# Quantised attentions: the turn of the probabilities by transposing DMAs of widened 8-bit levels, weights loaded in pieces

## The diff under test

In both quantised attentions the multiplication by the reciprocal sum now writes unsigned 8-bit levels into a tile of its own, with the clip at 255 in the same instruction. ScalarE copies these levels to bf16 (`convert`), and a transposing DMA from SyncE's queue writes them, turned, to where `weigh` reads (`turn`). PE's transposes of these units and the two `turned` steps are gone, and so are the PSUM banks that they filled. The float32 tile of a unit is free once the levels are written; level tiles and bf16 tiles rotate two deep. The bf16 tiles lie in the space of the last layer's weights, so these are loaded after the last turn. The weights of `geglu`, `sa`, `swiglu`, `mh` and `drive` are loaded in 17 pieces, each placed behind a turn in the planner's graph (pieces of 512 KB), in the same queue. The table `LATER` has new values throughout, so the order of all tasks changes.

```diff
+TURNED = 2.6
 LATER = {
...
-ARRIVE = {"a1": 10.0, "a2": 18.0, "ca": 22.0, "geglu": 34.0, "sa": 38.0, "swiglu": 51.0, "mh": 55.0, "drive": 100.0}
+ARRIVE = {"a1": 10.0, "a2": 18.0, "ca": 22.0}
+LATER_CHUNKS = {"geglu": 6, "sa": 2, "swiglu": 6, "mh": 2, "drive": 1, "late": 1}
+LANDS = {"geglu": 4.0, "sa": 4.0, "swiglu": 4.0, "mh": 4.0, "drive": 4.0, "late": 8.0}
...
-                e = work.add("tensor", "turn", a, (u, i), p, 0.9, *e,
-                             fills=[(("t", a.name, u, i, p), 2, (evacuate, "turned", a, (u, i), p))])
-                turned[2 * u + i] = e
-                evacuated.append(work.add(evacuate, "turned", a, (u, i), p, 1.25, e, v))
+                before = [("sync", "turn", a, divmod(n - 2, 2), p)] if n >= 2 else []
+                e = work.add("scalar", "convert", a, (u, i), p, 1.15 if a.self_attn else 0.8, *e, *before)
+                landed.append(work.add("sync", "turn", a, (u, i), p, 0.15, e, v, lag=TURNED))
...
+        def levels(u, i, p):
+            n = (2 * u + i) % 2
+            return vs_flat[p][:, 256 * n:256 * n + 256].bitcast(U8)
+
+        def staged(u, i, p):
+            n = 2 * p + (2 * u + i) % 2
+            return w3[:, 512 * n:512 * n + 512].bitcast(BF16)
...
+                    def turn(a, part, p):
+                        u, i = part
+                        ft, tile = a.units[u]
+                        if not u and not i:
+                            eng.wait_ge(*(v_ready_v.at((a.name, p)) if a is A1 else banks.at(("o", A1.name, 0, p))))
+                        eng.wait_ge(*converted.at((a.name, u, i, p)))
+                        out = ptb(ft, p)[:, 8 * i:8 * i + 8, tile * P:(tile + 1) * P] if a is A1 else ptb2(p)[:, 16 * ft + 8 * i:16 * ft + 8 * i + 8, :]
+                        eng.dma_start_transpose(out=out, in_=staged(u, i, p)).then_inc(*turned_in[p][i].next((a.name, u, i, p)))
...
-                    def turn(a, part, p):
-                        u, i = part
-                        key = ("t", a.name, u, i, p)
-                        ready(key, ...)
-                        e, out = e_part(a, u, i, p), banks.pair(key)
-                        for n in range(8):
-                            mm = eng.transpose(out[0:a.kp, n // 4, n % 4 * P:(n % 4 + 1) * P], e[:, n * a.kp:(n + 1) * a.kp], ident[:, :])
-                        mm.then_inc(*banks.filled(key))
...
                         for h in range(2):
-                            e = e_part(a, u, i, p)[:, h * TOKENS:(h + 1) * TOKENS]
-                            ins = eng.tensor_scalar(e, e, rsum[:, r, h:h + 1], MAGIC, ALU.mult, ALU.add)
+                            cut = slice(h * TOKENS, (h + 1) * TOKENS)
+                            ins = eng.tensor_scalar(levels(u, i, p)[:, cut], e_part(a, u, i, p)[:, cut], rsum[:, r, h:h + 1], 255.0, ALU.mult, ALU.min)
                         ins.then_inc(*probs_ready_v.next((a.name, u, i, p)))
-
-                    def turned(a, part, p):
-                        ...
-                        eng.tensor_scalar(ptb(ft, p)[:, 8 * i:8 * i + 8, tile * P:(tile + 1) * P],
-                                          banks.pair(key).rearrange("p b (n q) -> p (b n) q", q=P), -MAGIC, 255.0, ALU.add, ALU.min) \
-                            .then_inc(*banks.released(key, turned_v, (a.name, u, i, p)))
...
-                        eng.tensor_scalar(e, e, 255.0, MAGIC, ALU.min, ALU.add).then_inc(*norm_step.next(("up", a.name, u, i, p)))
+                        eng.tensor_scalar(levels(u, i, p)[:, 0:8 * CTX], e, 255.0, None, ALU.min).then_inc(*norm_step.next(("up", a.name, u, i, p)))
...
-                    def turned(a, part, p):
-                        ...
-                        eng.activation(ptb2(p)[0:CTX, 16 * ft + 8 * i:16 * ft + 8 * i + 8, :],
-                                       banks.pair(key)[0:CTX].rearrange("p b (n q) -> p (b n) q", q=P), ACT.Identity, bias=magic[0:CTX, 1:2]) \
+                    def convert(a, part, p):
+                        ...
+                        if a is A1:
+                            ins = eng.activation(staged(u, i, p), levels(u, i, p), ACT.Copy)
+                        else:
+                            ins = eng.activation(tiles(staged(u, i, p), 8)[:, :, 0:CTX], tiles(levels(u, i, p)[:, 0:8 * CTX], 8), ACT.Copy)
+                        ins.then_inc(*converted.next(key))
```

More of the change, by code:

```diff
@@ L9 @@
 BF16 = mybir.dt.bfloat16
+U8 = mybir.dt.uint8
 X = mybir.AxisListType.X
@@ L78 @@
[L78 to L82, removed]
@@ L98 @@
[L98 to L102, removed]
+    "clock lag None": 2.14, "clock load x": 0.52, "clock weights a1": -0.01, "pool b_bias lnq": 0.55,
@@ new lines @@
+    "pool spread a2": -2.31, "pool state None": -1.37, "scalar b_drive None": -2.08, "scalar b_exps ca": 2.21,
+    "scalar b_exps ca late": 0.6, "scalar b_exps mh": -0.32, "scalar b_exps mh late": -0.1, "scalar b_hidden swiglu": 2.16,
+    "scalar b_norm ca_n": 2.48, "scalar b_norm ca_n late": 3.47, "scalar b_norm lnq": 1.98, "scalar b_norm lnu": 2.57,
+    "scalar b_norm mlp_n": 2.61, "scalar b_normalise ca_n": 1.42, "scalar b_normalise ca_n late": -0.27,
+    "scalar b_normalise mlp_n": 0.81, "scalar b_queries ca": -0.99, "scalar b_queries ca late": 1.92,
@@ new lines @@
+    "scalar b_queries mh": 1.91, "scalar b_squares ca_n": 2.62, "scalar b_squares ca_n late": -3.54,
+    "scalar b_squares mlp_n": 1.64, "scalar context_keys a2": -1.76, "scalar context_keys ca": 0.79,
+    "scalar context_keys mh": 1.34, "scalar context_values a2": -1.56, "scalar context_values ca": -0.61,
+    "scalar convert a2": 0.39, "scalar exp_table None": 0.55, "scalar exps a1": 0.37, "scalar exps a2": 0.29,
+    "scalar exps sa": -0.25, "scalar exps3 None": 2.31, "scalar hidden geglu": 1.17, "scalar keys a1": 0.02,
@@ new lines @@
+    "scalar keys sa": -0.34, "scalar norm ln1": 1.85, "scalar norm ln2": -0.2, "scalar norm lnc": 0.71,
+    "scalar norm sa_n": 2.18, "scalar outputs a1": 0.36, "scalar outputs a2": 0.66, "scalar outputs3 None": 2.57,
+    "scalar queries a1": -0.06, "scalar queries a2": -0.46, "scalar queries sa": 0.01, "scalar queries3 None": 0.19,
+    "scalar squares sa_n": 0.29, "scalar values ca": -0.71, "scalar values sa": 1, "sync chunk drive": -0.15,
+    "sync chunk geglu": 0.12, "sync chunk late": 1.72, "sync chunk mh": -0.65, "sync chunk swiglu": -0.93,
@@ new lines @@
+    "tensor b_queries mh": -0.2, "tensor b_scores ca": 1.19, "tensor b_scores ca late": -2.2, "tensor b_scores mh late": -2.35,
+    "tensor b_scores_t ca": 0.91, "tensor b_scores_t ca late": -0.86, "tensor b_turn_max ca": -2.96,
+    "tensor b_turn_max ca late": -1.94, "tensor b_turn_max mh": -0.01, "tensor b_turn_max mh late": 0.01,
+    "tensor b_weigh ca": 0.36, "tensor b_weigh ca late": 0.76, "tensor b_weigh mh late": -0.09, "tensor compose None": 2.02,
+    "tensor compose3 None": 0.36, "tensor context_keys a2": 2.81, "tensor context_keys ca": 3.19,
@@ new lines @@
+    "tensor context_keys mh": -0.14, "tensor context_values a2": -0.75, "tensor context_values ca": 1.26,
+    "tensor context_values mh": 1.81, "tensor down geglu": -0.42, "tensor hidden geglu": 0.04, "tensor keys a1": -1.47,
+    "tensor keys sa": -0.86, "tensor kv None": 0.31, "tensor norm ln1": -0.16, "tensor norm ln2": 0.74, "tensor norm ln3": 0.11,
+    "tensor norm lnc": -2.43, "tensor out a1": 0.8, "tensor out a2": 0.53, "tensor out3 None": 2.54,
+    "tensor preload None": 0.12, "tensor queries a1": -1.25, "tensor queries a2": 1.06, "tensor queries sa": 1,
@@ new lines @@
+    "tensor queries3 None": 0.24, "tensor residual3 None": 0.36, "tensor residual_out None": 0.48, "tensor scores a1": 1.18,
+    "tensor scores a2": -0.15, "tensor scores sa": 0.11, "tensor scores3 None": -3.69, "tensor scores_t sa": 0.89,
+    "tensor turn3 None": 0.22, "tensor turn_max sa": 0.95, "tensor values sa": 1.15, "tensor weigh a1": 1.06,
+    "tensor weigh a2": 0.37, "tensor weigh sa": 1.51, "tensor weigh3 None": -7.02, "vector b_hidden swiglu late": 0.84,
+    "vector b_maxima ca": 2.69, "vector b_maxima ca late": 3.31, "vector b_maxima mh": -0.32, "vector b_maxima mh late": -0.33,
@@ new lines @@
+    "vector b_moments ca_n": -1.22, "vector b_moments ca_n late": 0.4, "vector b_moments lnq": 1.44,
+    "vector b_moments lnu": -2.41, "vector b_moments lnu late": -0.46, "vector b_moments mlp_n": 2.14,
+    "vector b_norm lnq late": 0.12, "vector b_norm lnu late": 0.2, "vector b_norm mlp_n late": 0.13,
+    "vector b_normalise lnq": 1.84, "vector b_normalise lnq late": 1.54, "vector b_normalise lnu": 1.29,
+    "vector b_normalise lnu late": -0.06, "vector b_outputs ca": 2.62, "vector b_outputs ca late": 2.57,
@@ new lines @@
+    "vector b_queries mh late": 1.09, "vector b_residual ca": 1.04, "vector b_residual ca late": -1.81,
+    "vector b_residual sa": 0.76, "vector b_residual sa late": 2.44, "vector b_residual swiglu late": 0.42,
```

(94 more changed lines are left out.)

99 lines of the change are left out of this document (44 added, 55 removed).

## The computation

```python
def _fq(x, delta, zp, n_bits):
    xi = _round_ste(x / delta) + zp
    xq = jnp.clip(xi, 0.0, 2.0 ** n_bits - 1.0)
    return (xq - zp) * delta

def _attn(x, ctx, wq, wk, wv, wo, bo, dq, dk, dv, dw):
    ...
    sim = jnp.einsum('bhid,bhjd->bhij', _fq(q, dq, 128.0, 8), _fq(k, dk, 128.0, 8)) * SCALE
    attn = jax.nn.softmax(sim, axis=-1)
    out = jnp.einsum('bhij,bhjd->bhid', _fq(attn, dw, 0.0, 8), _fq(v, dv, 128.0, 8))
    out = out.transpose(0, 2, 1, 3).reshape(b, n, D)
    return out @ wo + bo

h1 = _ln(x, ln1_g, ln1_b)
x = _attn(h1, h1, a1_wq, ..., d_w1) + x
h2 = _ln(x, ln2_g, ln2_b)
x = _attn(h2, context, a2_wq, ..., d_w2) + x
```

## Baseline

| what | before |
|---|---|
| median time | 467.13 us |
| profiled execution: time / span of its slowest core | 468.33 us / 466.6 us |
| busy share of the span: PE, PE weight loads | 86%, 62% |
| busy share: VectorE, ScalarE, GpSimd | 57%, 44%, 17% |
| cores of that execution | 457.3 to 466.6 us |
| DMA traffic | 17.53 MB, nearly all in the first 55 us |
| chain that ended last, by engine | PE 68%, DVE 18%, ACT 6% |

### One profiled run, no edit

One profiled execution on the slowest core, in us unless ns is written; L12 is line 12 of the kernel. 1 busy time (PEld: TensorE's weight loads), 2 busy tenths in 40 slices (PEclk: granted clock), 3 DMA queues, 4 the chain that ended last, 5 costly groups with the idle time before them and its releaser, 6 DMA issues.

```text
span 466.6 us, 16481 instructions; the slowest of 8 cores (457.3 to 466.6 us)
## 1 busy us (share of the span) xinstructions
PE 401.3 (86%) x7232; PEld 289.2 (62%) x7232; DVE 265.2 (57%) x639; ACT 206.6 (44%) x695; POOL 78.8 (17%) x128
## 2 busy tenths in 40 slices
PE   0797776865789999979879999999999999999895
PEld 0575555554578888655558878767667554654453
DVE  0479989698675220875446475367457566200365
ACT  1177764543464232448573441252343343333592
POOL 4332335034451100000010110200200200200001
PEclk9995798786789999999999999999999999999998
DMA  6999500000000000000000000000000000000001
GB/s 174 316 339 324 175 1 0 2 1 1 0 1 0 1 22 2 22 1 3 2 1 4 2 4 4 3 5 4 4 5 4 5 3 4 3 4 5 1 1 46
DMA packets 4646, 17.53 MB, mean 38 GB/s; under 512 B 966, under 2 KB 2912, under 8 KB 3552
## 3 DMA queue, kind: packets, MB, share of 16 engines
q1 hardware_dynamic: 4432, 15.44, 10.6%
q10 hardware_dynamic: 144, 1.05, 0.7%
HBM read 15.43 MB, written 0.52 MB: 34 GB/s over the span
## 4 chain that ended last, share of the span: by engine, by line
PE 68%; DVE 18%; ACT 6%; issue 4%; DMA 2%; SPq 1%; POOL 1%; DVEq 0%; ACTq 0%; POOLq 0%
PE psum L1462 30%; PE psum L1425 6%; PE psum L1256 5%; PE psum L1467 4%; DVE nmax L1951 3%; PE psum L1438 3%; PE psum L1338 3%; PE psum L1265 2%; PE psum L1044 2%; DVE turned_late L2033 2%; ACT work L2623 2%; DVE work L2023 2%; DMA a_pad<-in_AT 2%; DVE nmp L1969 2%; PE psum L1325 1%
## 5 line engine op out<-in xcount | busy, mean ns | idle before, releaser
L1462 PE MATMUL psum<-w_l 128*32 128x128 f32 (+3 forms) x2544 | 114.6, 280 | 0.7 <-issue 0.7
L2605 ACT ACTIVATE scanned<-psum 64x2 f32<-64x2 f32 x255 | 42.7, 167 | 88.3 <-PE psum L1462 87.9
L1462 PEld LDWEIGHTS psum<-scanned,a_pad 128*32 128x32 f32 x1032 | 38.4, 108 | 50.3 <-ACT scanned L2605 43.3
L1462 PEld LDWEIGHTS psum<-w_l 128*32 128x32 f32 x2544 | 66.2, 110 | 3.4 <-issue 1.9
L1462 PE MATMUL psum<-scanned,a_pad 128*32 128x2 f32 (+1 forms) x1032 | 59.9, 182 | 1.1 <-issue 0.2
L1338 PE MATMUL psum<-ident,work 128*128 128x128 f32 (+1 forms) x192 | 31.3, 322 | 14.9 <-DVE work L2042 4.9
L2458 ACT ACTIVATE work<-psum,nbias,qs 128x256 f32<-128x256 f32 x64 | 35.2, 564 | 10.7 <-DVE nbias L1954 10.7
L1338 PEld LDWEIGHTS psum<-ident,work 128*128 128x128 f32 (+1 forms) x192 | 26.9, 172 | 19.0 <-DVE work L2023 7.0
L1187 POOL TENSOR_TENSOR brstd<-bms,half 128x1 f32<-128x1 f32 x16 | 8.8, 547 | 171.5 <-DVE bms L2073 92.4
L1951 DVE TENSOR_REDUCE nmax<-psum 128x4 f32<-128x1024 f32 (+1 forms) x24 | 25.8, 1075 | 7.6 <-PE psum L1309 7.6
L1425 PE MATMUL psum<-hT,w_l 128*128 128x256 f32 x128 | 29.7, 384 | 0.0
(11 more groups left out here) (245 smaller groups left out, 720.9 us busy)
## 6 DMA issues: line engine op xcount, KB each, us to landing
w_l<-in_w_l SPq DMA_DIRECT2D x2, 3072.0 KB, 26.9
w_l<-in_w_l SPq DMA_DIRECT2D x4, 1024.0 KB, 18.2
w_l<-in_w_l ACTq DMA_DIRECT2D x1, 1024.0 KB, 8.5
w<-in_w_l SPq DMA_DIRECT2D x1, 1024.0 KB, 38.0
rows<-in_rows SPq DMA_DIRECT2D x1, 768.0 KB, 7.3
x_res<-in_x SPq DMA_DIRECT2D x2, 256.0 KB, 9.3
w_l<-x_res SPq DMA_DIRECT2D x4, 128.0 KB, 2.4
out<-work SPq DMA_DIRECT2D x4, 128.0 KB, 1.8
```

Of the source, the lines that this page charges most:

```text
L1462: mm = eng.matmul(out[cut], weights[:, cut], moving, start=start, stop=stop, skip_group_check=True)
L2605: eng.activation(G[0:STATE, :, n + 1], zs[s][0:STATE, n, :], ACT.Silu) \
```

## A guess before measuring

The prediction took VectorE, the fullest engine in the quantised attentions, as the bound, with ScalarE becoming as full. About half of 19.4 us reaches the end: 467 - 10 - 1 = 456 us, range 444 to 471 us.

## Measured

Run time went up by 0.54%.

The changed kernel takes 470.84 us (median of 30 runs) beside 468.37 us for the kernel before (27 runs): ratio 1.0054, 95% interval 1.0032 to 1.0076. It became slower by half a per cent. 456 us had been forecast.

A forecast was written before the change was run, and what follows sets the result against it.

The forecast's parts named there:

- about half of it, 10 us, reaches the end: Two quantised attentions: of 19.4 us leaving VectorE only about half shortens the kernel, as ScalarE becomes as full.
- VectorE is the fullest engine of the stage: Two quantised attentions, up to about 140 us: VectorE 17.4 and 18.5 of 20 us busy, ScalarE 15.2 and 11.4.
- 16 evacuations of 1.21 us leave it: VectorE loses 16 evacuations of 1.21 us, 19.4 us in all, nearly all in the quantised attentions.
- A transposing DMA takes about 3 us: Turn of 256 KB: estimated 3 us, from a plain 128 KB DMA within the core landing in 2.4 us.
- is exposed only at the last unit before each product with the values: Turns in the quantised attentions: exposed only there, and the other sequence's work covers most of that.
- the later weights have time to land: Loads of the later weights: they arrive in time; no separate size given.
- The prediction's way to the other side: SyncE's queue shared with weight pieces: 24 turns of 6 us or more, end near 490 us; slower by over 2%: 0.19.
- GpSimd stands nowhere in the sum: Quantised attentions: no change of GpSimd's work counted; GpSimd named only as an engine that PE waits for.
- ScalarE gains about 15 us and becomes the fullest engine: Quantised attentions: copies 17.6 + 6.4 less evacuations 8.9, about 15 us more; ScalarE as full as VectorE, above all early.
- The sum: Whole kernel: 467 - 10 - 1 = 456 us.
- The clock may stay low in exchange: TensorE in the quantised attentions: losing about 31 us of transposes mainly removes waits, but may keep the clock low; unsized.

## Review

### Why the prediction was wrong

The prediction said: 19.4 us of work leave VectorE, about half of it, 10 us, reaches the end, and the time is 456 us. Measured were 470.8 us, a ratio of 1.0054 (1.0032 to 1.0076) to the kernel before: slower, not faster. **The main cause that the runs show is that the turn of the probabilities, a transposing DMA for each unit, now shares SyncE's queue with the weights: with the later weights loaded at the start again and nothing else undone, the kernel takes 0.9942 of the time before (0.9901 to 0.9983) and is faster than it.** Below, ratios are also given as times on a scale where the kernel before takes 467.13 us and the changed one 469.7 us. Moving the weights takes 5.2 us off; GpSimd's products, which the change made twice as long, cost 2.9 us; undoing both takes 8.0 us off. Each of these differences has an interval of some 2 us to either side, so the order of their sizes is not sure. 5.7 us between 461.7 us, with both undone, and the forecast 456 us stay open.

- *VectorE is the fullest engine of the stage, and 16 evacuations of 1.21 us leave it.* The work did leave: from 40 to 80 us VectorE falls from 17.4 and 19.2 of 20 us to 15.8 and 15.9 us on core 3. That VectorE set the pace was read from its busy share, and no run tested it alone.
- *A transposing DMA takes about 3 us, is exposed only at the last unit before each product with the values, and the later weights have time to land.* The 3 us were right where nothing stood in front in the queue: 3.0 to 3.1 us. **The failed step is the second half: the prediction asked whether the weights come in time, not what they stand in front of.** 16 weight pieces of 512 KB, each 5.4 us from issue to landing, are issued between the turns. 7 to 9 of the 24 turns of each core took over 4 us, the longest 7.1 to 8.9 us. The last turn of `a1` on core 3, issued at 99.08 us, 0.6 us after a piece, landed after 5.27 us, and PE waited 3.5 us for it; ScalarE waited up to 4.1 us to reuse a tile that a turn was still reading. The prediction's way to the other side, turns of 6 us or more in a queue shared with the pieces, had this mechanism, but for all 24 turns and with an end near 490 us; it was a matter of a few turns and of some 5 us. The Trainium skill, page "DMA: Bandwidth & Descriptors", section "Queues, rings and completion order", says that each DMA engine takes the descriptors of one queue in the order of their ring. The trace agrees: the first packet of the turn issued at 99.08 us starts at 101.4 us, when 75 of the 128 packets of the piece (99.6 to 102.8 us) have started. With the weights early, the longest landing after 84 us is 3.4 to 4.9 us. The wait does not vanish, though: the first turns, before 48 us, then stand behind the whole weights and take up to 9.9 us. So 5.2 us is what this one move gives, and not all that the shared queue costs.
- *GpSimd stands nowhere in the sum: a term put at nothing.* The prediction counted VectorE, ScalarE and PE, though the change puts a minimum in the place of an addition in GpSimd's products. They went from 0.59 to 1.20 us (means), 19.4 us more GpSimd time in all, by chance as much as VectorE gave. The type of the output has no part in it: with float32 written instead, the product stayed at 1.14 us (medians from here); with the addition of 0 in place of the minimum with 255 and 8-bit output it took 0.505 us, and the kernel 0.9993 (0.9962 to 1.0023) of the time before.
- *ScalarE gains about 15 us and becomes the fullest engine.* Right in kind and size: 1.055 us a copy, 16.8 + 5.7 us of copies for 8.8 us of evacuations, and 18.6 and 17.9 of 20 us. With the copies of `a1` cut to an eighth of their columns, 12 us less work, the changed kernel gave 4.4 us, and 3.9 us with the other two causes gone (0.9884 to 0.9801). So about a third of that ScalarE time reaches the end. The prediction deducted some 9 us for it, more than twice as much, so this cost, foreseen, is not the reason of the miss.
- *The sum.* 467 - 10 - 1 = 456 us, a gain of 11 us. With the weights early and the short GpSimd product the kernel takes 461.7 us (0.9884, 0.9853 to 0.9915): a gain of 5.4 us, half of the 11 forecast. That 10 of the 19.4 us reach the end is thus not borne out either; even with ScalarE's copies cut to an eighth as well, the gain is 9.3 us. Of the open 5.7 us, a part can lie in the first turns: in the kernel of 461.7 us ScalarE still waits 3.3 to 7.2 us per core for one of them, around 48 us. That wait, the other waits for turns, and the new order of all tasks were not tried by a run.
- *"The clock may stay low in exchange."* It fell somewhat: 0.72, 1.00 and 0.83 from 40 to 100 us on core 3 before, and 0.83, 0.84 and 0.73 after, with 168 unused matmuls in the place of PE's 192 transposes. What this costs was not measured. With those left out it fell to 0.50 and 0.60 from 40 to 80 us. Before the change 24 unused matmuls were enough in this stretch of core 3, so it is likely that the transposes had kept the clock up beside their work.

### What to carry to other kernels

When work moves from an engine to a DMA, list everything else that goes through that queue, before and between: a median landing of 3.3 us says nothing of the 8.9 us that the longest one took. Moving the bulk loads to the start helped (5.2 us), but the first small transfers then stood behind them. Read a diff's arithmetic per engine: a minimum in place of an addition cost nothing on VectorE and doubled GpSimd's product. Where several engines are nearly as full as the fullest, relief for that one is worth much less than its length: here 5.4 to 9.3 of 19.4 us, once the new waits were taken away, and nothing before.

### What was not expected of the hardware

- GpSimd's two-operation product of 128x256 float32 by a per-partition factor takes 1.14 us (median of 32, core 1) with multiply and minimum with 255, whether it writes 8-bit levels or float32. With multiply and add it takes 0.505 us writing 8-bit levels (addition of 0) and 0.626 us writing float32 (addition of a large constant, the kernel before). VectorE takes 0.354 us with multiply and minimum (median), and 0.356 us with multiply and add.
- A transposing DMA of 128x1024 bf16 within the core lands 3.0 to 3.1 us after its issue when nothing is in front of it, and SyncE spends 1.22 us to issue it, against 0.56 us for a 512 KB weight piece. With the 24 of them and the weights in pieces, the packets of core 3 go from 4,646 to 31,719, of which 26,502 are under 512 bytes.
- The two causes in different places, the queue and GpSimd, added up within what the intervals can tell: 5.2 and 2.9 us alone, 8.0 us together, each with some 2 us to either side.
